# Two of four units of probabilities per batch turned by VectorE in 32x32 squares and moved by copies, values weighed last in their step

## The chip, the cores and the metric

The kernel runs on all 8 cores of one Trainium2 chip. Each core takes 8 of the 64 batch elements through the whole network, and no core talks to another. The metric is the device time of the slowest core, in microseconds. A core has five engines with a queue of instructions each: PE (TensorE), DVE (VectorE), ACT (ScalarE), POOL (GpSimd) and SP (SyncE, which here issues all transfers). An engine takes its instructions in the order written; engines meet at semaphores.

## What is computed

Two layers, all in float32, over x of 64 x 128 x 128 with a context of 64 x 77 x 96. In each layer:

```
x = attention(norm(x), norm(x)) + x          # 128 keys
x = attention(norm(x), context) + x          # 77 keys
x = gated feed-forward(norm(x)) + x          # 128 -> 2 x 512 -> 128

def attention(xq, xc, Wq, Wk, Wv, Wo, bo):   # 16 heads of 64
    q, k, v = xq @ Wq, xc @ Wk, xc @ Wv
    attn = softmax(q k^T * scale)            # per head, queries x keys
    return (attn @ v) @ Wo + bo
```

## The kernel before

Each core holds its 8 batches ("batch" below is one of these 128 x 128 slices) in SBUF. A layer is a self-attention phase of 8 batches, a cross-attention phase of 8 batches, and the feed-forward part. A batch is cut into four **units** of four heads each (`HG = 4`, `UPB = 4`), and unit k runs as a software pipeline over **steps** S: each engine walks through the same list of steps and in step S does its share of several units.

- Step k: PE makes the unit's scores (`make_scores`, three products into one of two PSUM banks `sc_ps`), and DVE takes the row maxima (L902).
- Step k+1 (`EXP_LAG`): ACT takes four exponentials (`exponentials`, L774), DVE the reciprocals of the sums (L926), POOL scales the probabilities (L492).
- Step k+3 (`T_LAG`): PE turns the four 128 x J squares of probabilities by four transposes into `tr_ps` (`turn_probs`, L640), since the product with the values needs the keys on the partitions; ACT copies the result to `pt` (`copy_turned`, L785).
- Step k+4 (`PV_LAG`), for the last unit of a batch only: PE weighs the values for all 16 heads, in two halves of 8 heads (`weigh_values`, L657; one product per head, of which the profile counts two records each), and DVE copies the two halves to `ot` (L934).
- Step k+5 (`Y_LAG`): PE projects (`project`, L670), and DVE adds the residual.

I number the four steps of a batch **position 0 to 3**: at position q the scores of its unit q are made. At position 3 the values of the batch before are weighed, at position 0 after it they are projected; the four turnings of a batch's units stand at its position 3 (unit 0) and at positions 0, 1 and 2 of the next batch (units 1, 2, 3).

Beside these units PE makes **items**, set in steps by the class `Plan`: `w` (products of keys with the folded query-key matrices, L505 to L507 into `it_ps`; ACT rounds each, L748, and DVE makes the rest, L821), `v` (the values, copied by DVE, L830), `x`, `p` and `a` (turned rows, folded matrices, feed-forward). A table sets in which of eight steps of two self-attention batches the eight `w` items of the next two stand. In a step PE first makes scores, then the first item (`plan.first`), the turning, the weighing, the projection, and then the rest of the items. On DVE the order in a step is maximum, rest of the first item, reciprocal, copy of weighed values, then the other items. SP issued its loads in a list of their own, each behind a wait for its buffer.

```
EXP_LAG, T_LAG, PV_LAG, Y_LAG = 1, 3, 4, 5
for s, count in enumerate((0, 0, 3, 1, 0, 2, 2, 0)):
```

Of the kernel before, what the change touches and what calls it, by code (L numbers as in the profile page):

```python
# [12 lines left out]
P = 128  # L13
# [3 lines left out]
HG = 4  # L17
UPB = HEADS // HG
LAYERS = 2
# [4 lines left out]
VRING, PRING, TRING = 2, 4, 5  # L24
# [27 lines left out]
class Attention:  # L52


    def __init__(self, n, group, keys, kv_dim, heads_per_item):
        self.n, self.G, self.J, self.E, self.HI = n, group, keys, kv_dim, heads_per_item
        self.JP = keys + keys % 2
        self.GJ = group * self.JP
        self.groups = B // group
        self.w_items = HEADS // heads_per_item  # L60

# [8 lines left out]
class Plan:  # L70
# [13 lines left out]
    def __init__(self):  # L84
# [10 lines left out]
        for L in range(LAYERS):  # L95
# [12 lines left out]
            for g in range(1, SELF.groups):  # L108
# [6 lines left out]
                for s, count in enumerate((0, 0, 3, 1, 0, 2, 2, 0)):  # L115
# [100 lines left out]
def block_kernel(nc, x_in, ctx_in, wqk, wv, wo, bo, par, w1, w2, out):  # L216
# [20 lines left out]
    with ctx:  # L237
# [38 lines left out]
        pt = sb("pt", [P, TRING, HG * P])  # L276
# [43 lines left out]
        turned, pt_s = sem("turned"), sem("pt_s")  # L320

        pv, ot_s, y_half = sem("pv"), sem("ot_s"), sem("y_half")
# [17 lines left out]
        HI_NO = {it: i for i, it in enumerate(it for it in no if it[0] in "pw")}  # L340

# [16 lines left out]
        def resid_before(L, n, b):  # L358

            return residual_no(L, n, b) - B + 1  # L360

        @block.sync
        def _(sp):
# [29 lines left out]
            for L in range(LAYERS):  # L393

                sp.wait_ge(item_made, done("p", L, 0, 1, 1))
                load_raw(L, 1, 0)
                load_raw(L, 1, 1)

                splits_done(("wv", L, 0, 1))
                if L:  # L400
                    sp.wait_ge(ff_y, L * B)
                load_wv(L, 1)
                if L:

                    sp.wait_ge(y_half, 2 * att_batch(L, 0, 0))
                    load_wo(L, 1)

                sp.wait_ge(item_made, done("p", L, 1, 1, 1))
                sp.dma_start(raw_f, w1[L]).then_inc(f1_in, 16)
                if L + 1 < LAYERS:  # L410
                    splits_done(("wv", L, 1, 1))
                    load_wv(L + 1, 0)

                    sp.wait_ge(y_half, 2 * att_batch(L, 1, 0))
                    load_wo(L + 1, 0)

                    splits_done(("f1", L, 0, 1))
                    load_raw(L + 1, 0, 0)
                    load_raw(L + 1, 0, 1)
# [82 lines left out]
        def _(pe):  # L502
# [128 lines left out]
            def turn_probs(L, n, b, q, k):  # L631
                J = PHASES[n].J
                pe.wait_ge(probs_normed, k + 1)
                if L and n == 0 and b == 0 and q == 0:
                    pe.wait_ge(resid, residual_no(L - 1, 2, B - 1) + 1)
                if k:

                    pe.wait_ge(pt_s, k)
# [4 lines left out]
            def weigh_values(L, n, b, q, k):  # L643

                J, ab, R = PHASES[n].J, att_batch(L, n, b), residual_no(L, n, b)
                pe.wait_ge(pt_s, k + 1)
                pe.wait_ge(ot_s, 2 * ab)
# [6 lines left out]
                for half in range(2):  # L654
                    for h in range(half * HEADS // 2, (half + 1) * HEADS // 2):
                        u, t, col = k - UPB + 1 + h // HG, h % HG, h % (HEADS // 2) // 2 * P
                        ins = nc.tensor.matmul(ot_ps[half][DH * (h % 2):DH * (h % 2) + DH, col:col + P],  # L657
                                               v_sb[0:J, ab % VRING, h * DH:(h + 1) * DH],
                                               pt[0:J, u % TRING, t * P:(t + 1) * P], start=True, stop=True)
                    ins.then_inc(pv, 1)  # L660

            def project(L, n, b, q, k):
                ab = att_batch(L, n, b)
                if b == 0:
                    pe.wait_ge(wo_in, 16 * (2 * L + n + 1))
                for half in range(2):
                    pe.wait_ge(ot_s, 2 * ab + half + 1)
# [5 lines left out]
            def ff_project(L, b, chunks=range(FC)):  # L673
                if b == 0 and L == 0:
                    pe.wait_ge(f2_in, 16)
                if chunks[0] == 0 and (b >= FG or b % 2 == 0):

                    if b < FG:
                        pe.wait_ge(*((pt_s, (L + 1) * LAYER_UNITS) if b == 0 else (ot_s, (L + 1) * LAYER_UNITS // 2)))
# [16 lines left out]
            for S in STEPS:  # L696
# [7 lines left out]
                if unit:  # L704
                    turn_probs(*unit)
                unit = unit_at(S - PV_LAG)
                if unit and unit[3] == UPB - 1:
                    weigh_values(*unit)
# [24 lines left out]
        def _(act):  # L733
# [34 lines left out]
            def exponentials(L, n, b, q, k):  # L768
                ph = PHASES[n]
                act.wait_ge(nmax_s, k + 1)  # L770
                if k >= PRING:
                    act.wait_ge(turned, k - PRING + 1)
# [6 lines left out]
            def copy_turned(L, n, b, q, k):  # L779
                J = PHASES[n].J  # L780
                act.wait_ge(turned, k + 1)
                if k >= TRING:
# [233 lines left out]
```

## Time and profile before

| | us |
|---|---|
| three runs: median (lowest to highest) | 452.29 (452.08 to 452.39) |
| the profiled execution | 452.26 |
| span of its slowest core, core 6 | 450.5 |
| spans of the 8 cores | 449.2 to 450.5 |
| time outside the span | 1.8 |

The granted TensorE clock is 1.000 on every core. The page divides the span into 40 slices: PE is at nine tenths or more in 38 of them, DVE and ACT mostly between six and eight tenths. The page's columns "busy" count an engine's records without overlap; a matmul's record includes its way through the array, so two that follow each other overlap, and what one costs is read from start to start.

### The profile page before, as it was taken

What the parts mean: (1) busy time and instruction counts of PE and PEld (TensorE: products, weight loads), DVE (VectorE), ACT (ScalarE), POOL (GpSimd) and SP (SyncE); (2) the same over time, 40 slices, a digit from 0 to 9 for tenths busy, and PEclk for the clock granted to TensorE, in tenths of its full rate; (3) what the DMA queues carried; (4) which work ended last, traced back from release to release, by engine and by line L of the source; (5) the groups of instructions that cost most, each with busy time, mean ns of one, the idle gap of its engine ahead of it and who ended that gap; (6) DMA issues with size and microseconds to landing.
All of it is one profiled execution on the core that took longest, in us unless ns stands there. A gap on an engine that the chain in (4) does not pass through costs nothing.

```text
span 450.5 us, 10660 instructions; the slowest of 8 cores (449.2 to 450.5 us)
## 1 busy us (share of the span) xinstructions
PE 438.4 (97%) x3702; PEld 392.4 (87%) x3702; DVE 320.3 (71%) x780; ACT 332.3 (74%) x1343; POOL 171.4 (38%) x220
## 2 busy tenths in 40 slices
PE   8999999999999999999999999999999999999997
PEld 8878898888998997888988889898899899888897
DVE  3979687687767666765779776768876776676564
ACT  2787888778888877875368978787888788676722
POOL 2445643432324553431222545333423334434320
PEclk9999999999999999999999999999999999999999
DMA  7910000003001002000022000000100000000001
GB/s 202 265 37 0 2 2 1 0 3 95 1 10 39 2 2 95 1 1 2 1 83 82 1 2 1 1 1 2 49 1 2 1 2 2 0 2 1 1 1 48
DMA packets 4661, 11.81 MB, mean 26 GB/s; under 512 B 1344, under 2 KB 1856, under 8 KB 4608
## 3 DMA queue, kind: packets, MB, share of 16 engines
q1 hardware_dynamic: 4608, 11.13, 8.2%
q8 instruction: 30, 0.49, 0.4%
q14 instruction: 23, 0.19, 0.1%
HBM read 10.61 MB, written 0.52 MB: 25 GB/s over the span
## 4 chain that ended last, share of the span: by engine, by line
PE 86%; DVE 5%; ACT 5%; issue 2%; POOL 1%; ACTq 0%; POOLq 0%; DVEq 0%
PE ot_ps L657 13%; PE ot_ps L670 12%; PE tr_ps L640 11%; PE it_ps L505 9%; PE it_ps L507 8%; PE it_ps L506 8%; PE sc_ps L505 7%; PE sc_ps L506 5%; PE sc_ps L507 5%; ACT probs L774 3%; PE tr_ps L685 2%; PE ot_ps L685 2%; PE it_ps L525 1%; PE it_ps L563 1%; DVE xn L891 1%
## 5 line engine op out<-in xcount | busy, mean ns | idle before, releaser
L492 POOL TENSOR_TENSOR probs<-probs,rrec 128x308 f32<-128x308 f32 (+1 forms) x128 | 111.7, 873 | 213.2 <-DVE rrec L926 213.0
L774 ACT ACTIVATE probs<-sc_ps,nmax 128x128 f32<-128x128 f32 (+1 forms) x512 | 171.4, 357 | 6.4 <-DVE nmax L902 6.1
L774 ACT ACTIVATION_READ_ACCUMULATOR probs<-sc_ps,nmax 128x1 f32 x512 | 110.3, 215 | 0.0
L785 ACT COPY pt<-tr_ps 77x512 f32<-77x512 f32 (+1 forms) x128 | 75.7, 591 | 40.8 <-PE tr_ps L640 40.4
L821 DVE TENSOR_TENSOR w_lo<-it_ps,w_hi 128x312 fp32r<-128x312 f32 (+1 forms) x128 | 73.5, 584 | 28.8 <-ACT w_hi L748 27.4
L748 ACT CAST w_hi<-it_ps 128x312 fp32r<-128x312 f32 (+1 forms) x128 | 64.2, 506 | 30.8 <-PE it_ps L507 27.8
L902 DVE TENSOR_REDUCE nmax<-sc_ps 128x4 f32<-128x308 f32 (+1 forms) x128 | 73.5, 575 | 7.3 <-PE sc_ps L507 6.0
L640 PE MATMUL tr_ps<-ident,probs 128*128 128x128 f32 (+1 forms) x512 | 77.3, 273 | 0.2
L640 PEld LDWEIGHTS tr_ps<-ident,probs 128*128 128x128 f32 (+1 forms) x512 | 62.8, 143 | 8.5 <-issue 1.0
L657 PE MATMUL ot_ps<-pt,v_sb 128*64 128x128 f32 (+1 forms) x1024 | 63.0, 276 | 0.0
L670 PE MATMUL ot_ps<-wo_sb,ot 128*128 128x128 f32 x512 | 62.4, 275 | 0.0
L657 PEld LDWEIGHTS ot_ps<-pt,v_sb 128*64 128x64 f32 (+1 forms) x1024 | 55.2, 137 | 5.7 <-issue 5.7
L670 PEld LDWEIGHTS ot_ps<-wo_sb,ot 128*128 128x128 f32 x512 | 59.7, 192 | 0.0
L505 PE MATMUL sc_ps<-w_hi,xt_hi 128*128 128x312 f32 (+1 forms) x128 | 52.2, 408 | 4.6 <-ACT probs L774 3.8
L934 DVE COPY ot<-ot_ps 128x512 f32<-128x512 f32 x64 | 42.9, 685 | 11.1 <-PE ot_ps L657 10.6
L830 DVE COPY v_sb<-it_ps 128x512 f32<-128x512 f32 (+1 forms) x64 | 43.4, 681 | 3.0 <-PE it_ps L507 1.6
L506 PE MATMUL sc_ps<-w_lo,xt_hi 128*128 128x312 f32 (+1 forms) x128 | 45.0, 352 | 0.0
L507 PE MATMUL sc_ps<-w_hi,xt_lo 128*128 128x312 f32 (+1 forms) x128 | 44.9, 351 | 0.0
L505 PE MATMUL it_ps<-xt_hi,a_hi 128*128 128x256 f32 x128 | 38.5, 301 | 2.0 <-DVE xt_lo L854 0.9
L507 PE MATMUL it_ps<-xt_hi,a_lo 128*128 128x256 f32 x128 | 36.1, 282 | 0.0
L506 PE MATMUL it_ps<-xt_lo,a_hi 128*128 128x256 f32 x128 | 36.0, 281 | 0.0
L505 PEld LDWEIGHTS sc_ps<-w_hi,xt_hi 128*128 128x128 f32 x128 | 24.1, 189 | 13.4 <-ACT probs L774 6.1
(96 smaller groups left out, 699.3 us busy)
## 6 DMA issues: line engine op xcount, KB each, us to landing
raw<-in_wqk SPq DMA_DIRECT2D x4, 512.0 KB, 5.4
wo_sb<-in_wo SPq DMA_DIRECT2D x4, 512.0 KB, 7.4
raw<-in_wqk SPq DMA_DIRECT2D x4, 448.0 KB, 7.8
hid<-in_wv SPq DMA_DIRECT2D x2, 512.0 KB, 6.7
raw<-in_w SPq DMA_DIRECT2D x2, 512.0 KB, 4.0
hid<-in_wv SPq DMA_DIRECT2D x2, 384.0 KB, 6.8
f_sb<-in_w SPq DMA_DIRECT2D x1, 512.0 KB, 12.3
bo_bc<-in_bo SPq DMA_DIRECT2D x1, 384.0 KB, 10.2
```

Source lines behind the costliest of these rows:

```text
L492: nc.gpsimd.tensor_tensor(pr, pr, rrec[:, k % PRING, :].unsqueeze(2).to_broadcast([P, HG, J]), ALU.mult).then_inc(probs_normed, 1)
L505: nc.tensor.matmul(out_, l_hi, r_hi, start=True, stop=False)
L506: nc.tensor.matmul(out_, l_hi, r_lo, start=False, stop=False)
L507: return nc.tensor.matmul(out_, l_lo, r_hi, start=False, stop=True)
L640: ins = nc.tensor.transpose(tr_ps[0:J, t * P:(t + 1) * P], probs[:, k % PRING, t, 0:J], ident[:])
L657: ins = nc.tensor.matmul(ot_ps[half][DH * (h % 2):DH * (h % 2) + DH, col:col + P], v_sb[0:J, ab % VRING, h * DH:(h + 1) * DH], pt[0:J, u % ...
L670: ins = nc.tensor.matmul(y_ps[:, 0:P], ot[:, half, ch, :], wo_sb[:, n, c, :], start=(c == 0), stop=(c == CHUNKS - 1))
L748: nc.scalar.copy(w_hi[:, w_slot(g), cols], src[:, 0:ph.HI * ph.GJ]).then_inc(item_hi_s, 1)
L774: ins = nc.scalar.activation(probs[:, k % PRING, t, 0:ph.J], sc_ps[k % 2][:, t * ph.JP:t * ph.JP + ph.J], ACT.Exp, bias=nmax[:, k % PRING, ...
L785: nc.scalar.copy(pt[0:J, k % TRING, :], tr_ps[0:J, :]).then_inc(pt_s, 1)
L821: nc.vector.tensor_tensor(w_lo[:, w_slot(g), cols], src[:, 0:ph.HI * ph.GJ], w_hi[:, w_slot(g), cols].bitcast(F32), ALU.subtract).then_inc ...
L902: nc.vector.tensor_reduce(nmax[:, k % PRING, :], sc_ps[k % 2][:, 0:HG * ph.JP].rearrange("p (h j) -> p h j", h=HG)[:, :, 0:ph.J], AX.X, AL ...
```

## The change

- The turnings of units 0 and 1 of every batch leave PE (and ACT no longer copies them). DVE turns them instead (`turn_squares`): one instruction per unit turns every 32 x 32 square in place within its 32 partitions, from `probs` to `sq`. The squares are then on the wrong partitions, and SP moves them by transfers within SBUF, from `sq` to `pt_sq` (`move_squares`): 16 transfers per batch of 128 keys, 12 per batch of 77, each of 32 (or 16) partitions with 1 KB in each. They are issued when both units are turned.
- DVE turns unit 0 at the very end of position 3, and unit 1 at position 0 behind the reciprocal.
- `weigh_values` comes last in its step, behind the items, and takes the second half of the heads (units 2 and 3, turned by PE) first; the first half waits for the transfers (`moved`).
- ACT copies the weighed values of the first half, last in its step (`copy_weighed`); DVE copies the second half only.
- The `w` items move: from (0, 0, 3, 1, 0, 2, 2, 0) to (0, 0, 2, 1, 1, 1, 2, 1).
- SP's loads are tied into the walk through the steps.

```diff
-                for s, count in enumerate((0, 0, 3, 1, 0, 2, 2, 0)):
+                for s, count in enumerate((0, 0, 2, 1, 1, 1, 2, 1)):
                     for _ in range(count):
...
         rrec = sb("rrec", [P, PRING, HG])
-        pt = sb("pt", [P, TRING, HG * P])
+        pt = sb("pt", [P, BY_PE, HG * P])
+        sq = sb("sq", [P, SQUARES, BY_SQUARES * HG, SQUARE])
+        pt_sq = sb("pt_sq", [P, SQUARES, BY_SQUARES * HG, SQUARE])
         ot = sb("ot", [P, 2, CHUNKS // 2, P])
         gel = sb("gel", [P, 2, FG * P])
         hid = sb("hid", [P, FC * FG * P])
...
+        def copy_weighed(engine, copy, ab, half):
+
+            engine.wait_ge(pv, 2 * ab + HALF_NO[half] + 1)
+            if ab:
+                engine.wait_ge(y_half, 2 * (ab - 1) + half + 1)
+            copy(ot[:, half, :, :], ot_ps[half][:].rearrange("p (c n) -> p c n", n=P)).then_inc(ot_s[half], 1)
+        HALF_NO = (1, 0)
 
         @block.sync
         def _(sp):
...
+            def move_squares(L, n, b):
+
+                ab = att_batch(L, n, b)
+                sp.wait_ge(squares_turned, (ab + 1) * BY_SQUARES)
+                if ab:
+                    sp.wait_ge(pv, 2 * ab)
+                for j in range(PHASES[n].squares):
+                    rows = min(SQUARE, (PHASES[n].J - j * SQUARE + 15) // 16 * 16)
+                    for i in range(SQUARES):
+                        sp.dma_start(pt_sq[j * SQUARE:j * SQUARE + rows, i], sq[i * SQUARE:i * SQUARE + rows, j]).then_inc(moved, 16)
+
...
+                unit = unit_at(S - T_LAG)
+                if unit and unit[3] == BY_SQUARES - 1:
+                    move_squares(*unit[:3])
...
                 J, ab, R = PHASES[n].J, att_batch(L, n, b), residual_no(L, n, b)
-                pe.wait_ge(pt_s, k + 1)
-                pe.wait_ge(ot_s, 2 * ab)
+                pe.wait_ge(pt_s, turned_by_pe(k))
+                for half in range(2):
+                    pe.wait_ge(ot_s[half], ab)
                 if R:
 
                     pe.wait_ge(resid, R)
                 if (n, b) == (0, 0):
                     pe.wait_ge(item_out, done("p", L, 0, 1, 1))
                 pe.wait_ge(item_out, done("v", L, n, b, 1))
-                for half in range(2):
+                for half in (1, 0):
+                    if half == 0:
+                        pe.wait_ge(moved, moved_by(ab))
                     for h in range(half * HEADS // 2, (half + 1) * HEADS // 2):
-                        u, t, col = k - UPB + 1 + h // HG, h % HG, h % (HEADS // 2) // 2 * P
+                        u, t, col = h // HG, h % HG, h % (HEADS // 2) // 2 * P
+                        turned_h = pt_sq[0:J, :, h, :] if u < BY_SQUARES else pt[0:J, u - BY_SQUARES, t * P:(t + 1) * P]
                         ins = nc.tensor.matmul(ot_ps[half][DH * (h % 2):DH * (h % 2) + DH, col:col + P],
-                                               v_sb[0:J, ab % VRING, h * DH:(h + 1) * DH],
-                                               pt[0:J, u % TRING, t * P:(t + 1) * P], start=True, stop=True)
+                                               v_sb[0:J, ab % VRING, h * DH:(h + 1) * DH], turned_h, start=True, stop=True)
                     ins.then_inc(pv, 1)
 
...
             def project(L, n, b, q, k):
                 ab = att_batch(L, n, b)
                 if b == 0:
                     pe.wait_ge(wo_in, 16 * (2 * L + n + 1))
+                pe.wait_ge(ot_s[0], ab + 1)
                 for half in range(2):
-                    pe.wait_ge(ot_s, 2 * ab + half + 1)
+                    if half:
+                        pe.wait_ge(ot_s[1], ab + 1)
...
                     ff_rows = ff_rows[2:]
                 for it in plan.rest.get(S, ()):
                     item(it)
+                if weighed and weighed[3] == UPB - 1:
+                    weigh_values(*weighed)
                 if B - 1 not in ff_rows:
                     for b in ff_rows:
                         ff_project(L, b)
...
                     nc.scalar.activation(table_call[:], table_call[:], ACT.Exp)
                 unit = unit_at(S - T_LAG)
-                if unit:
+                if unit and unit[3] >= BY_SQUARES:
                     copy_turned(*unit)
-                for it in plan.late.get(S - 1, []) + plan.rest.get(S, []):
+                unit = unit_at(S - PV_LAG)
+                late = plan.late.get(S - 1, []) + plan.rest.get(S, [])
+                for it in late:
                     item_hi(it)
+                if unit and unit[3] == UPB - 1:
+                    copy_weighed(act, nc.scalar.copy, att_batch(*unit[:3]), 0)
 
         @block.vector
         def _(dve):
...
                 ins.then_inc(moments, 1)
 
+            def turn_squares(L, n, b, q, k):
+
+                ab, squares = att_batch(L, n, b), PHASES[n].squares
+                dve.wait_ge(probs_normed, k + 1)
+                if q == 0 and ab:
+                    dve.wait_ge(moved, moved_by(ab - 1))
+                nc.vector.transpose(sq[:, 0:squares, HG * q:HG * (q + 1), :].rearrange("p j t c -> p t j c"),
+                                    probs[:, k % PRING, :, 0:squares * SQUARE].rearrange("p t (j c) -> p t j c", c=SQUARE)
+                                    ).then_inc(squares_turned, 1)
+
             def norm_rows(X):
                 start, G = plan.groups[X][2:]
                 if X:
...
                     dve.wait_ge(exps, k + 1)
                     nc.vector.reciprocal(rrec[:, k % PRING, :], rsum[:, k % PRING, :]).then_inc(recips, 1)
+                unit = unit_at(S - T_LAG)
+                if unit and 0 < unit[3] < BY_SQUARES:
+                    turn_squares(*unit)
                 unit = unit_at(S - PV_LAG)
                 if unit and unit[3] == UPB - 1:
-                    ab = att_batch(*unit[:3])
-                    for half in range(2):
-                        dve.wait_ge(pv, 2 * ab + half + 1)
-                        if ab:
-                            dve.wait_ge(y_half, 2 * (ab - 1) + half + 1)
-                        nc.vector.tensor_copy(ot[:, half, :, :], ot_ps[half][:].rearrange("p (c n) -> p c n", n=P)).then_inc(ot_s, 1)
+                    copy_weighed(dve, nc.vector.tensor_copy, att_batch(*unit[:3]), 1)
                 unit = unit_at(S - Y_LAG)
                 last_rows = unit and unit[3] == UPB - 1
 
...
                         norm_rows(X)
+                unit = unit_at(S - T_LAG)
+                if unit and unit[3] == 0:
+                    turn_squares(*unit)
 
```

What this does to the order, at three places.

ACT, from the last item of one self-attention batch's position 3 into the next batch. Before, the exponentials (L774) stand right behind the copy of turned probabilities:

```order
L748 CAST w_hi<-it_ps 128x512
L785 COPY pt<-tr_ps 128x512
L774 ACTIVATE probs,rsum<-sc_ps,nmax 128x128 x4
L785 COPY pt<-tr_ps 128x512
L774 ACTIVATE probs,rsum<-sc_ps,nmax 128x128 x4
```

The same place now:

```order
L799 CAST w_hi<-it_ps 128x512
L389 COPY ot<-ot_ps 128x512
L825 ACTIVATE probs,rsum<-sc_ps,nmax 128x128 x4
L799 CAST w_hi<-it_ps 128x512
L825 ACTIVATE probs,rsum<-sc_ps,nmax 128x128 x4
```

The copy of weighed values `ot` now stands ahead of the next exponentials, both copies of `pt` are gone, and a rounding of an item (`w_hi`) has come into position 0.

DVE, positions 3 and 0 in the first self-attention phase. Before (two batches' boundary, from one maximum L902 to the residual L863):

```order
L902 TENSOR_REDUCE nmax<-sc_ps 128x4
L926 RECIPROCAL rrec<-rsum 128x4
L934 COPY ot<-ot_ps 128x512 x2
L891 TENSOR_SCALAR xn<-x,mv,rstd 128x128 x2
L902 TENSOR_REDUCE nmax<-sc_ps 128x4
L926 RECIPROCAL rrec<-rsum 128x4
L837 TENSOR_SCALAR xn<-it_ps,par_sb 128x256
L863 TENSOR_TENSOR x<-x,ot_ps 128x128
```

Now, at a boundary whose position 0 has a `w` item:

```order
L967 TENSOR_REDUCE nmax<-sc_ps 128x4
L876 TENSOR_TENSOR w_lo<-it_ps,w_hi 128x512
L991 RECIPROCAL rrec<-rsum 128x4
L389 COPY ot<-ot_ps 128x512
L945 STREAM_TRANSPOSE sq<-probs 128x4x4x32
L967 TENSOR_REDUCE nmax<-sc_ps 128x4
L876 TENSOR_TENSOR w_lo<-it_ps,w_hi 128x512
L991 RECIPROCAL rrec<-rsum 128x4
L945 STREAM_TRANSPOSE sq<-probs 128x4x4x32
L918 TENSOR_TENSOR x<-x,ot_ps 128x128
```

One copy of `ot` is left, unit 0 is turned behind it, and unit 1 (the second STREAM_TRANSPOSE, L945) stands behind the maximum, the item's rest and the reciprocal of position 0.

PE, the end of position 3 in self-attention. Before:

```order
L507 MATMUL sc_ps<-w_hi,xt_lo 128x512
L640 MATMUL tr_ps<-ident,probs 128x128 x4
L657 MATMUL ot_ps<-pt,v_sb 64x128 x16
L505 MATMUL sc_ps<-w_hi,xt_hi 128x512
```

Now:

```order
L552 MATMUL sc_ps<-w_hi,xt_lo 128x512
L550 MATMUL it_ps<-xt_hi,a_hi 128x256
L551 MATMUL it_ps<-xt_lo,a_hi 128x256
L552 MATMUL it_ps<-xt_hi,a_lo 128x256
L550 MATMUL it_ps<-xt_hi,a_hi 128x256
L551 MATMUL it_ps<-xt_lo,a_hi 128x256
L552 MATMUL it_ps<-xt_hi,a_lo 128x256
L706 MATMUL ot_ps<-pt,v_sb 64x128 x8
L706 MATMUL ot_ps<-pt_sq,v_sb 64x128 x8
L550 MATMUL sc_ps<-w_hi,xt_hi 128x512
```

The turning is gone from this step, the item stands ahead of the weighing, and only the 8 products on `pt_sq` need the moved squares; they are the last thing before the next batch's scores.

## Rows read from the trace of the kernel before

**Rows 1.** The page, engines: busy time, share, instructions.

```profile
PE 438.4 (97%) x3702; PEld 392.4 (87%) x3702; DVE 320.3 (71%) x780; ACT 332.3 (74%) x1343; POOL 171.4 (38%) x220
```


**Rows 2.** The page, chain that ended last, shares by engine and line.

```profile
PE ot_ps L657 13%; PE ot_ps L670 12%; PE tr_ps L640 11%; PE it_ps L505 9%; PE it_ps L507 8%; PE it_ps L506 8%; PE sc_ps L505 7%; PE sc_ps L506 5%; PE sc_ps L507 5%; ACT probs L774 3%; PE tr_ps L685 2%; PE ot_ps L685 2%; PE it_ps L525 1%; PE it_ps L563 1%; DVE xn L891 1%
```


**Rows 3.** Timeline, PE, 50 to 64 us: start us, us, engine, line.

```profile
50.53 1.97 PE L657 MATMUL ot_ps<-pt,v_sb 128*64 128x128 f32 x32
52.43 0.50 PE L505 MATMUL sc_ps<-w_hi,xt_hi 128*128 128x512 f32 x1
...
56.73 0.28 PE L507 MATMUL it_ps<-xt_hi,a_lo 128*128 128x256 f32 x1
56.85 0.60 PE L640 MATMUL tr_ps<-ident,probs 128*128 128x128 f32 x4
57.21 0.36 PE L505 MATMUL it_ps<-xt_hi,a_hi 128*128 128x256 f32 x1
57.41 0.28 PE L506 MATMUL it_ps<-xt_lo,a_hi 128*128 128x256 f32 x1
```


**Rows 4.** Timeline, PE: where batches start in the first layer.

```profile
27.04 0.50 PE L505 MATMUL sc_ps<-w_hi,xt_hi 128*128 128x512 f32 x1 [0.23 <-ACT probs L774]
...
78.32 0.50 PE L505 MATMUL sc_ps<-w_hi,xt_hi 128*128 128x512 f32 x1
...
93.42 0.48 PE L505 MATMUL sc_ps<-w_hi,xt_hi 128*128 128x512 f32 x1
...
120.39 0.31 PE L505 MATMUL sc_ps<-w_hi,xt_hi 128*128 128x312 f32 x1
...
130.81 0.42 PE L505 MATMUL sc_ps<-w_hi,xt_hi 128*128 128x312 f32 x1
...
164.19 0.41 PE L505 MATMUL sc_ps<-w_hi,xt_hi 128*128 128x312 f32 x1
...
213.27 1.16 PE L525 MATMUL it_ps<-raw 64*128 64x128 f32 x16
```


**Rows 5.** Timeline, SP: its issues of transfers.

```profile
1.16 0.42 SPq L366 DMA_DIRECT2D raw<-in_wqk  x1
1.63 0.43 SPq L382 DMA_DIRECT2D par_sb<-in_par  x1
...
104.23 0.35 SPq L409 DMA_DIRECT2D raw<-in_w  x1
104.62 0.43 SPq L369 DMA_DIRECT2D hid<-in_wv  x1
```


**Rows 6.** Transfers issued from 436 us: size, us from issue to landing.

```profile
out_y<-x SPq DMA_DIRECT2D x1, 256.0 KB, 2.0
out_y<-x SPq DMA_DIRECT2D x2, 128.0 KB, 1.9
```


**Rows 7.** Timeline, ACT: copy and exponentials, 128 keys, then 77.

```profile
53.86 0.59 ACT L785 COPY pt<-tr_ps 128x512 f32<-128x512 f32 x1 [0.72 <-PE tr_ps L640]
...
55.63 0.22 ACT L774 ACTIVATION_READ_ACCUMULATOR probs<-sc_ps,nmax 128x1 f32 x1
...
174.81 0.58 ACT L785 COPY pt<-tr_ps 77x512 f32<-77x512 f32 x1 [0.88 <-PE tr_ps L640]
...
176.41 0.21 ACT L774 ACTIVATION_READ_ACCUMULATOR probs<-sc_ps,nmax 128x1 f32 x1
```


**Rows 8.** Timeline, DVE: what follows what, and the copies.

```profile
51.89 0.17 DVE L926 RECIPROCAL rrec<-rsum 128x4 f32<-128x4 f32 x1
51.97 1.27 DVE L934 COPY ot<-ot_ps 128x512 f32<-128x512 f32 x2
```


**Rows 9.** Timeline, ACT then DVE: a product rounded, its rest, the reciprocal.

```profile
57.05 0.59 ACT L748 CAST w_hi<-it_ps 128x512 fp32r<-128x512 f32 x1 [1.20 <-PE it_ps L507]
...
57.67 0.69 DVE L821 TENSOR_TENSOR w_lo<-it_ps,w_hi 128x512 fp32r<-128x512 f32 x1 [0.64 <-ACT w_hi L748]
58.28 0.17 DVE L926 RECIPROCAL rrec<-rsum 128x4 f32<-128x4 f32 x1
```

More of the change, by code:

```diff
@@ L18 @@
 UPB = HEADS // HG
+BY_SQUARES = 2
+BY_PE = UPB - BY_SQUARES
 LAYERS = 2
@@ L60, in __init__ @@
         self.w_items = HEADS // heads_per_item
+        self.squares = -(-keys // SQUARE)
 SELF = Attention(0, 2, P, P, 2)
@@ L319, in block_kernel @@
         scores, nmax_s, exps, recips, probs_normed = sem("scores"), sem("nmax_s"), sem("exps"), sem("recips"), sem("probs_normed")
-        turned, pt_s = sem("turned"), sem("pt_s")
-        pv, ot_s, y_half = sem("pv"), sem("ot_s"), sem("y_half")
+        turned, pt_s, squares_turned, moved = sem("turned"), sem("pt_s"), sem("squares_turned"), sem("moved")
+        pv, y_half = sem("pv"), sem("y_half")
+        ot_s = [sem(f"ot_s{i}") for i in range(2)]
         gate, gelu, ff_y = sem("gate"), sem("gelu"), sem("ff_y")
@@ L340, in block_kernel, with turned_by_pe, wait_probs_free, moved_by @@
         HI_NO = {it: i for i, it in enumerate(it for it in no if it[0] in "pw")}
+        def turned_by_pe(k):
+            return k // UPB * BY_PE + max(0, k % UPB + 1 - BY_SQUARES)
+        def wait_probs_free(engine, k):
+            if k % UPB < BY_SQUARES:
+                engine.wait_ge(squares_turned, k // UPB * BY_SQUARES + k % UPB + 1)
+            else:
+                engine.wait_ge(turned, turned_by_pe(k))
+        def moved_by(ab):
+            return 16 * SQUARES * sum(PHASES[bb // B % 2].squares for bb in range(ab + 1))
         def ff_y_ps(b):
@@ L678, in ff_project @@
                     if b < FG:
-                        pe.wait_ge(*((pt_s, (L + 1) * LAYER_UNITS) if b == 0 else (ot_s, (L + 1) * LAYER_UNITS // 2)))
+                        pe.wait_ge(*((pt_s, turned_by_pe((L + 1) * LAYER_UNITS - 1)) if b == 0 else (ot_s[1], (L + 1) * 2 * B)))
                     else:
@@ L703, in _ @@
                 unit = unit_at(S - T_LAG)
-                if unit:
+                if unit and unit[3] >= BY_SQUARES:
                     turn_probs(*unit)
                 unit = unit_at(S - PV_LAG)
-                if unit and unit[3] == UPB - 1:
-                    weigh_values(*unit)
+                weighed = unit
                 unit = unit_at(S - Y_LAG)
@@ L797, in _ @@
                 unit = unit_at(S - T_LAG)
-                if unit:
+                if unit and unit[3] >= BY_SQUARES:
                     copy_turned(*unit)
-                for it in plan.late.get(S - 1, []) + plan.rest.get(S, []):
+                unit = unit_at(S - PV_LAG)
+                late = plan.late.get(S - 1, []) + plan.rest.get(S, [])
+                for it in late:
                     item_hi(it)
+                if unit and unit[3] == UPB - 1:
+                    copy_weighed(act, nc.scalar.copy, att_batch(*unit[:3]), 0)
         @block.vector
```

68 lines of the change are left out of this document (38 added, 30 removed).

## The prediction

> **What bounds the kernel now.** I read the page first: PE is busy 438.4 of 450.5 us, 97% of the span, while DVE and ACT stand at 71% and 74% [rows 1]. The chain that ended last agrees: its largest parts are PE's, 13% the weighing, 12% the projection, 11% the turning of the probabilities, L640 [rows 2]. So what leaves PE can leave the time, as long as nothing else ends later. The timeline of PE prices the turning: four transposes start at 56.85 and the next product at 57.21, 0.36 us, and that product gives way only 0.20 us later, against 0.12 between such products otherwise (56.73 to 56.85). One unit's turning costs 0.44 us [rows 3]. The weighing starts at 50.53 and ends with the next start at 52.43: 1.90 us, 0.95 per half [rows 3]. Last I cut the first layer at the starts of batches, since the change adds one wait per batch and what counts is each batch's length against that wait [rows 4].
>
> **What it removes.** Half of 128 turnings leave PE: 64 x 0.44 = 28.2 us, all on the path while PE is the bound. ACT loses 64 copies and gains 32, DVE gains 64 turnings and loses 32 copies; as neither engine is full, I cost these sums at nothing, and only their place in the order counts. What hides them is PE's work of some 12 us per batch; without that cover DVE's extra 0.7 us per batch would show. If nothing else happened each batch would be 0.88 shorter, except that the w items shift (six products 0.12 apart, 0.7 us of PE each): self-attention batches 0, 2 and 4 lose one and 1, 3 and 5 gain one. The time would be 452.3 - 28.2, near 424.
>
> **What it adds: a loop once per batch.** PE's weighing of the first half is the last work of position 3 and waits for all transfers. These wait for the turning of unit 1 on DVE at position 0. That stands behind the reciprocal, which waits for the exponentials on ACT, and these now stand behind ACT's copy of the half just weighed, which waits for PE. So from the end of one weighing to the end of the next there is a chain, and no batch can be shorter. Its terms for 128 keys:
>
> - hand-over from PE to ACT, 0.1 (estimate; ACT's rounding ends at 57.64 and DVE starts at 57.67 [rows 9], so one between engines is 0.03 and more);
> - copy and four exponentials on ACT, from 53.86 to 55.63 + 0.22: 1.99 [rows 7];
> - hand-over 0.05, and the reciprocal, behind which DVE goes on 0.08 later (51.89 to 51.97) [rows 8];
> - the turning. No row shows one. Below it cannot be shorter than the reciprocal of four elements, 0.17; above I take twice a copy of 512 elements, 1.3. It moves 512 elements as the copies do, which take 1.27 for two, so I take 0.65 [rows 8];
> - hand-over to SP 0.05, then 16 issues. At the start SP issues a transfer every 0.47 us (1.16 to 1.63), and the one at 1.63 (`par_sb`, 128 x 28 numbers, 14 KB) took its 0.43 all the same. Alone in its queue one takes 0.35, and the next starts 0.39 later and takes 0.43 again [rows 5]. I take 0.47, with 0.37 as the low end, and 15 x 0.47 = 7.05 to the last start;
> - from its issue to landing 2.0 us at 256 KB and 1.9 at 128 KB [rows 6]; by that slope 1.75 to 1.8 at 32 KB. I take 1.75, with 1.0 and 2.0 as the ends;
> - the half weighed, 0.95 [rows 3].
>
> Sum: 0.1 + 1.99 + 0.05 + 0.08 + 0.65 + 0.05 + 7.05 + 1.75 + 0.95 = **12.67 us**. For 77 keys copy and exponentials take 174.81 to 176.62, 1.81 [rows 7], the turning of three squares in four 0.5, and 11 gaps 5.17: **10.46 us**.
>
> A w item first in position 0 makes it worse. DVE must then make the item's rest before the reciprocal, and ACT rounds the item only behind the exponentials. Rounding starts at 57.05, the reciprocal at 58.28: 1.23 us more less the hand-over, 1.2 [rows 9]. The new table puts such an item there in self batches 1, 3 and 5, so their chain is 13.87. Batch 7 has a smaller one (312 columns), for which I take 0.9: 13.57.
>
> Turning unit 0 costs nothing here: it waits for the same transfers as PE and takes 0.65, beside PE's 0.95 for the half. The projection waits for ACT's copy, 0.6 behind the end of the weighing [rows 7], and scores cover that. Of SP's loads those of 512 KB stand ahead of the transfers at a few batches; they are issued before the turning ends, so I charge nothing, and about 0.5 us each if that cover is gone.
>
> **The sum, per layer**, each stretch before [rows 4] against the longer of its work and its chain:
>
> - self batch 0 has no such chain and loses one turning and one item: -1.1;
> - batches 1 to 4, 51.28 us (27.04 to 78.32), mean work after 11.9: chain 2 x 13.87 + 2 x 12.67 = 53.08, +1.8;
> - batch 5, 15.10: work is longer, -0.88 + 0.71 = -0.2;
> - batches 6 and 7, 26.97: chain 12.67 + 13.57 = 26.24, -0.7;
> - cross batch 0, 10.42, waits for the 16 transfers of the last self batch: 12.67, +2.25;
> - cross 1 to 3, 33.38: 31.5, -1.9;
> - cross 4 to 7 and the feed-forward steps to the last weighing, 49.08: 5 x 10.46 = 52.3, +3.2.
>
> Together +3.35. I take the second layer, which runs the same steps, as the first: **+6.7 us**. The profiled execution took 452.26 (span 450.5 and 1.8 around it), at the median of the runs, 452.29. So **459.0**.
>
> Here a rule bears on it. The Trainium skill (DMA: Bandwidth & Descriptors, section on latency and other measured facts) says that the round trip of the write's receipt to the target dominates a transfer's fixed cost and that main memory is the slowest target, and gives about 0.6 us to the first byte on this path. The rows show only stores to main memory, so no row bears it out; by that rule landing would come earlier than my 1.75, which is rival C below. The same skill's Vector Engine (DVE) Microarchitecture Reference, section on the reshape front-end, says that the turning array sustains one element per cycle per lane, which would put 512 elements near my 0.65 (an estimate); no run here shows it, and it speaks against rival D.
>
> **Rivals.**
>
> - **B, SP issues faster.** These transfers have 32 partitions, all shown have 96 or 128. If each takes the lone 0.35 and a gap of 0.02 [rows 5], chains are 11.2 (12.4) and 9.4. Then batches 1 to 4 save 3.1, batch 5 0.2, batches 6 and 7 1.8 (their work), cross 0 costs 0.8, cross 1 to 3 save 2.6, the rest 1.5, batch 0 1.1: -9.5 per layer, **433**. This is the other side: it decides from a spacing of about 0.45 down, where 13 chains a layer lose 15 x 0.02 each and the sum turns. For it: the lone issues. Against it: the 14 KB transfer issued no faster.
> - **C, transfers within SBUF land sooner**, 1.0 from the issue (the low end). Chains 11.9 (13.1) and 9.7: -1.2, -0.2, -1.8, +1.5, -2.6, -0.1, -1.1, or -5.5 per layer, **441**. For it: the stores' slope says little below 128 KB. Against it: 0.35 of the 1.0 is issue.
> - **D, turning costs twice a copy**, 1.3 and 1.0: 0.6 more in some 13 chains a layer, +15: **474**.
> - **E, gain and loss cancel.** With landing at 1.5 each of some 13 chains a layer that are longer than their work loses 0.25, 3.3 in all, as much as the sum: near **452.5**.
>
> **How the numbers follow.** A measurement of this kernel tells 0.2%, 0.9 us, from nothing. Forecast 0.52 (its own range 451 to 466, of which 0.03 faster and 0.02 same), B 0.14, C 0.18, D 0.07, E 0.09 (0.02 faster, 0.04 same, 0.03 slower). Faster 0.14 + 0.18 + 0.03 + 0.02 = 0.37, same 0.06, slower 0.47 + 0.07 + 0.03 = 0.57. The range takes in C and most of the forecast's upper side and leaves out B's centre and D's: 437 to 468.
>
> **What would show it.** Right: PE idle once per batch before the second weighed half, 1 to 2 us, released by a transfer; the last batches of 77 keys near 10.5 us where they took 49.08 / 5 = 9.8 [rows 4]; SP's issues 0.47 apart; the turning near 0.65. Busy PE falls to about 410. Wrong: no wait for `moved`, or batches below 9.5. If self batches 1 and 3 are no longer than 2 and 4, the item's term is wrong. Should PE's new pauses lower its granted clock, the time is above the range.

## The result and the profile after

The changed kernel takes **577.8 us** (median of 4 runs, 574.05 to 582.2) where the kernel before took 452.34 in the same comparison: a ratio of 1.278, 95% interval 1.268 to 1.287. The forecast was 459.0 with a range up to 468. The direction was the likelier one, the size is far outside the range: +125.5 us instead of +6.7. In some executions of any of these kernels the cores of one die show a lower granted clock and take longer; all times here are of executions without that.

The page after, engines, granted clock and the chain that ended last, beside [rows 1, 2]:

```profile
PE 470.8 (82%) x3446; PEld 412.9 (72%) x3446; DVE 336.5 (58%) x812; ACT 316.7 (55%) x1311; POOL 171.0 (30%) x220
...
PEclk9989879898879887789799789989798988778879
...
SPq 45%; PE 22%; DMA 12%; DVE 8%; issue 7%; ACT 7%; ACTq 0%; DVEq 0%
```

PE was 97% busy [rows 1]; now no engine is over 82%, and the chain that ended last, formerly PE's [rows 2], is 45% SP issuing transfers. PE has 256 instructions less and is busy 32 us longer: its granted clock, 1.000 before, now stands between 7 and 9 tenths in the slices, 0.882 on average on this core, and between its stretches of work it pauses.

Two groups of the page: the weighing with its wait, and the turning. After `|` stand busy us, mean ns of one, and the idle time before:

```profile
L706 PE MATMUL ot_ps<-pt_sq,v_sb 128*64 128x128 f32 (+1 forms) x512 | 51.3, 364 | 92.5 <-DMA pt_sq<-sq 92.5
...
L945 DVE STREAM_TRANSPOSE sq<-probs 128x512 f32<-128x512 f32 (+1 forms) x64 | 40.2, 627 | 47.2 <-DMA pt_sq<-sq 46.6
```

Waits (us in total, times, longest), first those of ACT, PE and DVE, then one of SP's queue:

```profile
ACT ot L389 <- PE ot_ps L706: 151.8, 32, 8.1
...
PE ot_ps L706 <- DMA pt_sq<-sq: 92.5, 32, 5.7
...
DVE sq L945 <- DMA pt_sq<-sq: 46.6, 23, 4.9
```

```profile
SPq L432 <- DVE sq L945: 124.4, 32, 14.2
```

PE waits for the moved squares in all 32 batches, 92.5 us in all. That is the loop of the prediction, closed once per batch. One turn of it, from the chain that ended last (start us, us, what): self-attention batch 7, which has the smaller `w` item (312 columns) in position 0:

```profile
130.37 1.98 PE ot_ps L706 x16
132.34 0.72 PE sc_ps L550
133.06 0.43 PE sc_ps L551
...
134.44 0.27 PE it_ps L552
...
134.73 0.43 ACT w_hi L799
...
135.58 0.17 DVE rrec L991
135.75 0.61 DVE sq L945
...
136.38 0.51 SPq L432
136.89 0.04 issue
136.93 0.59 SPq L432
137.52 0.04 issue
137.56 1.51 SPq L432
139.08 0.04 issue
139.12 0.59 SPq L432
...
146.10 0.59 SPq L432
...
146.73 1.84 DMA pt_sq<-sq
148.57 0.04 issue
148.62 2.00 PE ot_ps L706 x16
```

Read it by the forecast's terms. From the end of one half weighed (132.34) to the first issue, below called the link, 4.04, forecast 2.92 + 0.9 = 3.82. From the first issue's start to the last's (146.73, where the piece of the landing starts) 10.35, forecast 7.05. Landing 1.84, forecast 1.75. The half 2.00, forecast 0.95. In all 18.27 against 13.57. The first issue is followed by the next after 0.55, the others after 0.63, and one transfer took 1.51 to issue instead of 0.59.

The link has nearly the forecast's size, but not its path. The forecast has the reciprocal wait for ACT's copy and exponentials. Here ACT was through with them at 134.38 and waited 0.35 us for PE's item, whose last product ended at 134.71: the link ran over PE's scores and item, and the granted clock from 130.4 to 134.5 was 0.50, the lower of the two levels (1.2 of 2.4 GHz). In a self batch without an item it ran over PE's scores and DVE's maximum:

```profile
44.79 0.72 PE sc_ps L550
...
46.36 0.69 DVE nmax L967
47.05 0.09 DVE rrec L991
```

Of the 14 links ahead of 16 transfers only 3 ran over ACT's copy as forecast; 9 ran over PE's scores, and 2 over turned rows (`x` items). That their sizes agree so well is partly luck: the two paths happen to be of about the same length. In most batches of 77 keys the link did run over ACT.

A batch of 77 keys, the same view:

```profile
178.89 1.12 PE ot_ps L706 x16
...
180.51 1.35 ACT probs L825 x8
...
181.98 0.56 DVE sq L945
182.54 0.02 issue
182.56 0.51 SPq L432
183.07 0.04 issue
183.11 0.59 SPq L432
...
189.44 1.80 DMA pt_sq<-sq
191.24 0.04 issue
191.28 1.12 PE ot_ps L706 x16
```

From 180.01 to the first issue 2.55 (forecast 2.59), the issues 6.88 (5.17), landing 1.80 (1.75), the half 1.12 (0.95): 12.39 with hand-overs, forecast 10.46. All transfers of `sq`, by their line (ns min/median/max; us to landing):

```profile
L432 SPq DMA_DIRECT2D pt_sq<-sq x448: 507/591/1660, 30.6 to 553.5; - x150
...
DMA to landing us min/median/max: 1.8/1.8/3.2
```

**The account.** Summed over the 32 batches' pieces in the chain that ended last, against the forecast's terms: issues 160.1 us for the 16 self batches (forecast 16 x 7.05 = 112.8) and 116.7 for the 16 cross batches (82.7), +81; the second half weighed, 51.3 us of L706 on `pt_sq`, where both halves together took 63.0 before (the page's group of L657), so 31.5 for one, +20; landing +3; links about +12, most of it where an item stands ahead of the turning. Together about 116 of the 118.8 us that the forecast lacked. The agreement is only near: the forecast charged work and not a chain at batch 5 of each layer. Of the 20 us some 5 are not the clock's, since the half alone took 1.12 at a granted clock of 1.00 too (178.89, above), for the 0.98 of the 31.5.

### The profile page after: what moved, and what is told of

Its sections match the earlier page's. It is cut to its first block, busy times and chain, and to the rows that moved or that the text cites. A ratio compares the mean times of both kernels' runs of the same rounds, so it can differ in the third digit from the quotient of the medians.

```text
span 577.4 us, 10534 instructions; the slowest of 8 cores (558.4 to 577.4 us)
## 1 busy us (share of the span) xinstructions
PE 470.8 (82%) x3446; PEld 412.9 (72%) x3446; DVE 336.5 (58%) x812; ACT 316.7 (55%) x1311; POOL 171.0 (30%) x220
## 3 DMA queue, kind: packets, MB, share of 16 engines
q1 hardware_dynamic: 25088, 24.79, 15.7%
## 4 chain that ended last, share of the span: by engine, by line
SPq 45%; PE 22%; DMA 12%; DVE 8%; issue 7%; ACT 7%; ACTq 0%; DVEq 0%
SPq L432 45%; DMA pt_sq<-sq 10%; PE ot_ps L706 9%; ACT probs L825 5%; DVE sq L945 4%; PE sc_ps L550 2%; PE tr_ps L735 2%; PE it_ps L550 2%; PE it_ps L552 1%; DMA x<-in_x 1%; PE it_ps L551 1%; PE ot_ps L735 1%; PE sc_ps L551 1%; PE sc_ps L552 1%; ACT w_hi L799 1%
## 5 line engine op out<-in xcount | busy, mean ns | idle before, releaser
L706 PE MATMUL ot_ps<-pt_sq,v_sb 128*64 128x128 f32 (+1 forms) x512 | 51.3, 364 | 92.5 <-DMA pt_sq<-sq 92.5
L706 PEld LDWEIGHTS ot_ps<-pt_sq,v_sb 128*64 128x64 f32 (+1 forms) x512 | 40.2, 185 | 100.3 <-DMA pt_sq<-sq 100.3
L389 ACT COPY ot<-ot_ps 128x512 f32<-128x512 f32 x32 | 18.8, 587 | 151.8 <-PE ot_ps L706 151.8
L720 PEld LDWEIGHTS ot_ps<-wo_sb,ot 128*128 128x128 f32 x512 | 84.4, 255 | 3.0 <-ACT ot L389 1.1
L720 PE MATMUL ot_ps<-wo_sb,ot 128*128 128x128 f32 x512 | 84.8, 336 | 0.4
L945 DVE STREAM_TRANSPOSE sq<-probs 128x512 f32<-128x512 f32 (+1 forms) x64 | 40.2, 627 | 47.2 <-DMA pt_sq<-sq 46.6
L550 PE MATMUL sc_ps<-w_hi,xt_hi 128*128 128x312 f32 (+1 forms) x128 | 57.6, 450 | 4.5 <-ACT probs L825 3.7
L836 ACT COPY pt<-tr_ps 128x512 f32<-128x512 f32 (+1 forms) x64 | 37.7, 590 | 30.2 <-PE tr_ps L685 29.8
L551 PE MATMUL sc_ps<-w_lo,xt_hi 128*128 128x312 f32 (+1 forms) x128 | 48.8, 382 | 0.0
L685 PE MATMUL tr_ps<-ident,probs 128*128 128x128 f32 (+1 forms) x256 | 38.5, 272 | 0.0
```

Of the source, the lines that this page charges most:

```text
L550: nc.tensor.matmul(out_, l_hi, r_hi, start=True, stop=False)
L551: nc.tensor.matmul(out_, l_hi, r_lo, start=False, stop=False)
L720: ins = nc.tensor.matmul(y_ps[:, 0:P], ot[:, half, ch, :], wo_sb[:, n, c, :], start=(c == 0), stop=(c == CHUNKS - 1))
L945: nc.vector.transpose(sq[:, 0:squares, HG * q:HG * (q + 1), :].rearrange("p j t c -> p t j c"), probs[:, k % PRING, :, 0:squares * SQUARE] ...
```

## The experiments

All are edits of the changed kernel. Beside them the kernel before took 452.11 to 452.53 us (medians). Where the number of transfers changes, the count that PE and DVE wait for changes with it. The code cuts show the main lines only; `...` marks what is left out.

**Is it the transfers at all?** `e1_one` issues one transfer per batch; the rest of `pt_sq` stays zero.

```diff
-                for j in range(PHASES[n].squares):
-                    rows = ...
-                    for i in range(SQUARES):
-                        sp.dma_start(pt_sq[j * SQUARE:j * SQUARE + rows, i], sq[i * SQUARE:i * SQUARE + rows, j]).then_inc(moved, 16)
+                sp.dma_start(pt_sq[0:SQUARE, 0], sq[0:SQUARE, 0]).then_inc(moved, 16)
```

> The changed kernel with one transfer of 32 x 1 KB per batch instead of 16 or 12 (the other squares stay unmoved, the rest of pt_sq holds zeros; everything else is as in the changed kernel). Theory S (the time goes into SP's issues, 0.63 us from one to the next, and the lower clock only follows from the pauses they make): the chain of a batch loses 15 x 0.63 and more and is near 6 us, shorter than any batch's work; no pause before the second weighed half, the granted clock back at 1.0, near 425 to 435 us. Rival C (the clock falls for another cause, the products on pt_sq or VectorE's turning): clock near 0.88 as before, well above 450. Rival O (order: ACT's copy ahead of the exponentials and the turning on DVE cost by themselves): clock 1.0, but 440 to 460.

Measured 430.55 us, as expected (one run; spans of the cores 427.6 to 428.8, clock 1.0):

```profile
PE 413.4 (96%) x3446; PEld 365.3 (85%) x3446; DVE 330.0 (77%) x812; ACT 315.3 (74%) x1311; POOL 172.0 (40%) x221
```

Everything but the other transfers is thus worth 22 us, 6 us less than the forecast's 28.2, and busy PE, 413.4, is near the forecast's 410. 147 us of the changed kernel hang on the number of transfers and what comes with it.

**Half the transfers.** `e2_half` changes `range(SQUARES)` to `range(2)`; half of the squares stay unmoved.

> The changed kernel with half of the transfers (i = 0 and 1 only: 8 or 6 per batch; the other squares stay unmoved). Theory S: the chain loses 8 x 0.63 = 5.0 us and its hold-ups, from some 17.2 to 11 to 12 in self-attention and from 13.5 to 9.5 in cross-attention, about the work of a batch: pauses mostly gone, clock near 1.0, 430 to 445 us. If loss were in proportion to transfers: half of 125 us, near 515. Rival C: clock stays near 0.88, above 500.

Measured 443.76 us, as expected; PE waits for `pt_sq` 7.2 us in all, 7 times. A time proportional to the number would be near 430.6 + 147 x 7 / 15 = 499. So the cost sets in late: below PE's own work of a batch the issues are hidden, and above it each costs, as the prediction's comparison of chain and work has it. The other 224 transfers add 134 us, 0.60 each, which is near their spacing of 0.63 (what the clock adds is in it).

**Is it the 32 partitions?** `e3_wide` issues as many transfers of 32 KB, 128 partitions of 256 bytes. They leave the squares on their own partitions, and those of 77 keys are not cut to 16 rows.

```diff
-                        sp.dma_start(pt_sq[j * SQUARE:j * SQUARE + rows, i], sq[i * SQUARE:i * SQUARE + rows, j]).then_inc(moved, 16)
+                        sp.dma_start(pt_sq[:, j, 2 * i:2 * i + 2], sq[:, j, 2 * i:2 * i + 2]).then_inc(moved, 16)
```

> The changed kernel with the same number of transfers and nearly the same bytes (the last of the three squares rows of cross-attention isn't cut to half), but each over 128 partitions with 256 bytes in each, and to the same partitions (so squares aren't put where they belong). It asks what makes an issue take 0.59 us where a load takes 0.43. If 32 partitions (few rows) make it slow: spacing back at 0.47, chain 2.4 us shorter, near 510 to 530 us. If it is that both ends lie in SBUF or that the issue comes with a queue of small ones: spacing stays at 0.63, time within 15 us of 578.

Measured 588.33 us, within the 15 us of 578 that were expected; from the chain:

```profile
123.86 0.60 SPq L431
```

An issue still takes 0.60 us, which is also the median of all 448. The shape is not what makes it dear.

**Is it that both ends are in SBUF?** `e9_load` keeps number, shape and waits and reads main memory (rows of `wo`) instead of `sq`; `e10_store` writes the same squares to a scratch in main memory instead of `pt_sq`. In neither do the squares reach `pt_sq`.

```diff
-    sp.dma_start(pt_sq[j * SQUARE:j * SQUARE + rows, i], sq[i * SQUARE:i * SQUARE + rows, j]).then_inc(moved, 16)
+    sp.dma_start(pt_sq[j * SQUARE:j * SQUARE + rows, i].rearrange("p t c -> p (t c)"), wo[0, 0][i * SQUARE:i * SQUARE + rows, j * 256:j * 256 + 256]).then_inc(moved, 16)
```

```diff
+    sp.dma_start(scratch[j * SQUARE:j * SQUARE + rows, i], sq[i * SQUARE:i * SQUARE + rows, j].rearrange("p t c -> p (t c)")).then_inc(moved, 16)
```

> The changed kernel, but the transfers read the same shape (32 or 16 partitions, 1 KB each) from main memory (rows of wo) instead of from sq, and write pt_sq as before; the squares themselves aren't moved. It asks for the cause of the spacing. If a source in SBUF makes an issue slow: spacing back to 0.47, time down by 16 x 2.4 + 16 x 1.8 = 65 us to some 510 (landing may take back a part). If shape or many issues in a row make it slow: spacing 0.63 and 570 to 590 us.

> The changed kernel, but the same number of transfers of the same shape go from sq to main memory, and pt_sq stays zero (the squares aren't moved). Loads of this shape were issued 0.46 apart, transfers from SBUF to SBUF 0.63. If it is the source in SBUF that makes an issue slow: 0.63 here too and 570 to 590 us. If it is that both ends lie in SBUF: 0.46 and near the 503 us of the loads (a store lands some 0.1 to 0.2 later: 500 to 515).

`e9_load` took 502.86 us (some 510 expected), `e10_store` 497.37 (500 to 515 expected). Their transfers by line and by size, the loads first:

```profile
L432 SPq DMA_DIRECT2D pt_sq<-in_wo x448: 310/419/1755, 29.1 to 478.8; - x150
```

```profile
pt_sq<-in_wo SPq DMA_DIRECT2D x384, 32.0 KB, 1.8
```

```profile
L433 SPq DMA_DIRECT2D scratch<-sq x448: 302/419/2046, 30.1 to 471.9; - x150
```

```profile
scratch<-sq SPq DMA_DIRECT2D x384, 32.0 KB, 1.6
```

With one end in main memory, whichever it is, an issue's median is 0.42 us; with both in SBUF 0.59. The two runs also write their transfers with one dimension less, as the last two are joined; the loads of `e6_dram` below keep three dimensions and have a median of 0.43, so that is not it. Moving one end is worth 75 to 80 us here, and it is what the rows before could not show, as all their transfers had one end in main memory. With 0.42 + 0.04 the spacing is 0.46, the forecast's 0.47. Even so `e9_load` is 44 us above the forecast's 459. What its trace has beyond the forecast are single issues of up to 1.755 us, links and landings longer than forecast, and a lower clock (PE busy 446.1); how the 44 us part among them no run tells.

**The lower clock.** Does PE lose time because it pauses? `e4_busy` puts 24 products that change nothing ahead of the wait for `moved`, `e11_busy12` 12 of them.

```diff
                     if half == 0:
+                        for i in range(24):
+                            nc.tensor.matmul(ot_ps[0][:, 0:P], ident_r[:], ident_r[:], start=True, stop=True)
                         pe.wait_ge(moved, moved_by(ab))
```

> The changed kernel with 24 products of 128 columns put ahead of PE's wait for the moved squares (their result is overwritten by the weighing), so that PE is busy in most of its pause. Theory S: the clock is held, the second weighed half takes 0.95 instead of 1.98 and the scores behind it 0.8 instead of 1.5; about 1.5 us less per chain, 31 chains: 525 to 540 us. The rest of the loss, from 452 to there, stays with SP's issues. Rival C in its strong form (the loss is the clock's): below 480. If the clock has another cause than the pauses: no gain, 578 or more.

> The changed kernel with 12 products of 128 columns ahead of PE's wait for the moved squares, half as many as in the run with 24, where they took 2.8 us and the time didn't fall (587.3). At 1.4 us they fit into the pause of 2.9 on average. If the clock's fall is worth what the rows suggest (the half weighed 1.98 instead of 1.0 in many batches, the item behind it slower): 555 to 570 us with the clock at 0.91 to 0.94. If the products only move the pause and the clock still falls: 575 to 582, clock 0.89.

Neither brought the gain that was expected. `e4_busy`: 587.3 us, granted clock 0.936 to 0.964; in its chain the added products stand on the path in some batches, and the half behind them takes 1.05:

```profile
146.22 2.83 PE ot_ps L703 x24
...
149.04 1.05 PE ot_ps L708 x16
```

What the half gives back against 2.00 is 0.95, and where they end behind the landing the added products cost a part of their 2.83. `e11_busy12`: 581.68 us, the time of its second case (575 to 582), but at a clock of 0.909 to 0.923 where that case had 0.89; 11 halves still take 1.97 to 2.00. So products in the pause raised the granted clock, without a gain in time. How much of the loss the lower clock causes no run isolates: the account's 20 us, some 15 of them the clock's, are worked out from rows.

**Start the loop earlier.** `e5_early` turns unit 1 ahead of the maximum of position 0, not behind it and the item.

```diff
+                unit = unit_at(S - T_LAG)
+                if unit and 0 < unit[3] < BY_SQUARES:
+                    turn_squares(*unit)
                 unit = unit_at(S)
...
-                unit = unit_at(S - T_LAG)
-                if unit and 0 < unit[3] < BY_SQUARES:
-                    turn_squares(*unit)
```

> The changed kernel with one instruction moved: VectorE turns unit 1 ahead of the maximum of position 0 instead of behind the reciprocal. All transfers stay, and so does their spacing. Theory S with the chain as forecast (weighing, ACT's copy and exponentials, reciprocal, turning, issues, landing, weighing): the links from the end of the weighing to the first issue, 2.85 us in self-attention (about 4.1 where an item stands ahead) and 2.55 in cross-attention, drop out but for a hand-over; some 3 us less in each of 31 chains: 480 to 495 us. If it weren't a chain but SP's throughput or PE's own pace that sets a batch: no change, 570 or more.

Measured 504.26 us, 73.5 less than the changed kernel, above the 480 to 495 expected. Three links in batches of 77 keys that still lie on its chain take 0.06 to 0.09 us, where they took 2.55. PE waits for `pt_sq` 44.7 us in 19 batches instead of 92.5 in 32:

```profile
PE ot_ps L706 <- DMA pt_sq<-sq: 44.7, 19, 4.8
```

**Fewer issues, by way of main memory.** `e6_dram` stores all squares of a batch to a scratch in main memory with one transfer, waits for it, and reads them back to their places in 4 (3 for 77 keys): 5 issues for 16. `e8_both` adds the early turning.

```diff
-                for j in range(PHASES[n].squares):
-                    rows = ...
-                    for i in range(SQUARES):
-                        sp.dma_start(pt_sq[j * SQUARE:j * SQUARE + rows, i], sq[i * SQUARE:i * SQUARE + rows, j]).then_inc(moved, 16)
+                sp.dma_start(scratch[:, 0:squares], sq[:, 0:squares].rearrange("p j t c -> p j (t c)")).then_inc(stored, 16)
+                sp.wait_ge(stored, 16 * (ab + 1))
+                for j in range(squares):
+                    rows = ...
+                    sp.dma_start(pt_sq[j * SQUARE:j * SQUARE + rows].rearrange("p i t c -> p i (t c)"), scratch[:, j].rearrange("(i r) x -> r i x", i=SQUARES)[0:rows]).then_inc(moved, 16)
```

> The changed kernel with the squares moved by way of main memory: one store of all squares of a batch (128 partitions, 4 KB each; 3 KB in cross-attention) and four (three) loads of 32 partitions with four runs of 1 KB each, the loads issued once the store has landed. 5 and 4 issues per batch instead of 16 and 12, but more bytes and two landings in a row. Theory S: chain 2.9 + store 3.0 + three gaps of 0.6 + landing 2.5 + 0.95 = 11.2 in self-attention and 10.4 in cross-attention: near the work of a batch, 430 to 450 us, clock above 0.97. If bytes or landings and not issues were what cost: above 550.

> Both edits: unit 1 turned ahead of the maximum, and the squares moved by way of main memory. Theory S: the chain is 8 to 8.5 us, no longer than the work of the shortest batch, so that nothing of the wait is left and the rest of the change shows: 426 to 434 us, close to the run with one transfer per batch (430.55) and below the kernel before (452.5).

`e6_dram` took 472.53 us, above the 430 to 450 expected. From its chain:

```profile
57.36 2.67 DMA scratch<-sq
...
61.34 4.13 DMA pt_sq<-scratch
...
73.44 5.20 DMA pt_sq<-scratch
```

The store's 2.67 and three issues are near the estimate, but these loads landed after 4.13 and 5.20 us, where 2.5 was expected and the median of all is 3.0. `e8_both` took 438.04 us, 4 us above the 426 to 434 expected, with PE back at 95%, its clock at 0.996 to 1.0 and 6.5 us of waits for `pt_sq`:

```profile
PE 416.4 (95%) x3446; PEld 365.1 (84%) x3446; DVE 330.7 (76%) x812; ACT 315.6 (72%) x1311; POOL 170.9 (39%) x220
```

**The version that beats both.** `e12_both_timed` is `e8_both` once more, in 4 runs; `e13_both_table` is the same with the old table of `w` items.

```diff
-                for s, count in enumerate((0, 0, 2, 1, 1, 1, 2, 1)):
+                for s, count in enumerate((0, 0, 3, 1, 0, 2, 2, 0)):
```

> The run with both edits (unit 1 turned ahead of the maximum, the squares moved by way of main memory) once more, timed in three rounds against the kernel before: 438 us plus or minus 3, 3% faster than before. Theory S has its chain no longer than the work of nearly every batch; the rest to the 430.55 of one transfer per batch stays with batches of 77 keys, where store and loads took 2.4 to 4.9 and 2.9 us.

> The same with the table of the w items put back to (0, 0, 3, 1, 0, 2, 2, 0). With the turning ahead of the maximum no item stands in the chain, so the item's place in position 0 costs nothing there, and the table can only matter through PE's work per step. If the new table was worth something by itself: 2 to 6 us slower than the run beside it. If it only fitted the chain: within 1.5 us.

440.14 us, 0.971 of the kernel before (0.968 to 0.975), and with the old table 442.85, 0.978 (0.974 to 0.982; whether that is 2% faster is unclear). So with a short loop the change gains 12 us. That is the change as a whole, with its table and its new order; what the turning in squares gives by itself no run separates. The intervals of the two just overlap: the new table is probably worth some 3 us, but that is not settled.

## Why the prediction was right in its mechanism and wrong in its size

- **PE as the bound, 28.2 us to be had.** Held: with one transfer the kernel takes 430.55 and PE is busy 413.4. In the changed kernel itself PE was forecast at 410 busy and shows 470.8, since the clock fell.
- **The loop once per batch and its links.** The loop held: all 32 batches wait for `pt_sq`, 2.9 us each on average where 1 to 2 were forecast. For 77 keys the link held in size and path, 2.55 us over ACT (2.59 forecast). For 128 keys the size held and the path mostly did not, as shown above. Links were forecast too short where an `x` item, or the first steps of the feed-forward part, stand ahead: 3.9 and 5.3 us at two places in the cross phase of the first layer, where I had 2.6, and 4.4 at self batch 6, where I had 2.9; with the rest some 12 us.
- **The turning, 0.65.** Measured 0.69 for four squares a head and 0.56 for three, where 0.65 and 0.5 were taken. Rival D (1.3) is refuted. The Trainium skill's Vector Engine (DVE) Microarchitecture Reference, section on the reshape front-end, has the turning array sustain one element per cycle per lane. The trace fits a steady rate per element: 512 elements took 0.693 and 384 took 0.562, so 128 more cost 0.13 us, about 1 ns each.
- **The issues, "15 x 0.47 = 7.05". This is the step that failed.** The spacing is 0.63, with one issue of 1.0 to 1.7 us in most self batches (18 such on the chain in all). 0.47 was read at loads from main memory [rows 5], and these transfers have both ends in SBUF; `e9_load` and `e10_store`, with one end in main memory, do show 0.42 + 0.04. I gave the term a low end, 0.37, and no upper one, though no row showed such a transfer: 0.16 more in 15 and 11 gaps is 2.4 and 1.8 us a batch, 67 us over 32 batches, with the held-up issues 81. The held-up issues I put at nothing, though the trace before has slow issues too, of larger loads, 0.54 to 1.96 us each between 3.5 and 10 us from its start (the longest is below). This is also why the range failed: of dearer terms the rivals held only the turning. But the issues are not all of it: with the forecast's own spacing `e9_load` still takes 503.

```profile
6.43 1.96 SPq L391 DMA_DIRECT2D f_sb<-in_w  x1
```

- **Landing, 1.75.** Measured 1.8 to 1.9 in most batches; the two rows by their slope give 1.82, not the 1.75 that I took. Rival C (1.0) is refuted. The Trainium skill (DMA: Bandwidth & Descriptors, section on latency and other measured facts) says that main memory is the slowest target of a write's receipt, which spoke for C. The traces do not agree for 32 KB: from the start of the issue 1.8 within SBUF, 1.8 from main memory to SBUF (`e9_load`), 1.6 from SBUF to main memory (`e10_store`); less the issue itself 1.2, 1.4 and 1.2.
- **The half weighed, 0.95: the second term that failed.** Measured 1.09 to 1.12 in some batches, 1.97 to 2.00 in others and between in a few, of 128 and of 77 keys alike, 20 us in all. The prediction named the cause ("Should PE's new pauses lower its granted clock, the time is above the range") and put it at nothing. Two stretches (us, busy time of each engine, then PEclk):

```profile
40.00:160.00 120.00, 96.98 (x708) 84.45 (x708) 72.01 (x164) 70.01 (x286) 37.12 (x41) 0.87 0.15 39
160.00:280.00 120.00, 96.05 (x697) 83.42 (x698) 60.80 (x158) 61.57 (x281) 33.99 (x46) 0.84 0.14 38
```

- **Rival B (issues faster than 0.45)** is refuted by the same rows. That short chains make the kernel faster, its other half, held: `e2_half` takes 443.76 and waits for 7.2 us only. **Rival E** had no part: nothing cancels at 0.63.
- **The item's term, 1.2.** Without an item the links of the self batches are 2.85 to 3.02 us (2.92 forecast); with a whole `w` item they are 3.92 and 4.17 in the first layer, where 4.12 was forecast, and 4.90 and 4.92 in the second. The sign that the prediction named came out for it: in the second layer batches 3 and 5 took 18.1 us, 2 and 4 15.7. Its reason held once (3.92, over ACT); in the other three the link ran over PE's scores and item. `e5_early` takes maximum, rest of the item and reciprocal of position 0 out from ahead of the turning and gains 73.5 us; how much of it is the item's and how much the clock's was not told apart.

## What to carry to other kernels

When a change adds a loop that closes once per stage, the number of transfers in it counts as much as their bytes: write the chain as terms, price the term with the largest multiplier (here 15 issues) from both sides, and take its price from a transfer of the same two ends, or call it open. Squares turned on DVE paid only after the loop was shortened at both ends, by turning earlier and by 5 issues instead of 16.

## What was not expected of the hardware

A transfer with both ends in SBUF takes SP 0.59 us to issue against 0.42 with one end in main memory, and 0.51 against 0.30 as the first of a batch; the shape hardly mattered (0.60 at 128 partitions of 256 bytes). Why it is so is open. Single issues take up to 1.66 us, and 2.05 in `e10_store`. What holds these up is open. Loads of 128 KB from the scratch landed up to 5.20 us after their issue where the median is 3.0; that too is open. Open are also the last 7 us between `e1_one`'s 430.6 and the 424 of a kernel that only loses its turnings.
